# A transformer layer on eight cores: FFN rows quantised by GpSimd, w2's sums on VectorE, ones written first

**Profiler page.** How to read it: one execution, slowest core, us unless ns; L and a number is a source line. 1 busy time by engine, 2 the same in 40 slices (tenths; PEclk the granted TensorE clock), 3 DMA queues, 4 the chain that set the end, 5 groups by cost and what they waited for, 6 DMA issues and landing times.

```text
span 105.1 us, 2112 instructions; the slowest of 8 cores (102.4 to 105.1 us)
## 1 busy us (share of the span) xinstructions
PE 81.6 (78%) x702; PEld 53.6 (51%) x702; DVE 69.2 (66%) x203; ACT 74.0 (70%) x113; POOL 52.6 (50%) x115
## 2 busy tenths in 40 slices
PE   4999999897866988888979989987879326967200
PEld 4997799776423553635425533553537224755100
DVE  2001446974799882207786895477899999999920
ACT  5001012594979999899698998559998999898240
POOL 7802064962256889921272075026440268576760
PEclk9999999999999999999999999999995555589955
DMA  0999962312662212333319600000000000000033
GB/s 15 226 252 241 304 240 59 91 50 86 210 239 75 57 52 78 100 106 56 26 3 142 263 0 0 6 0 0 3 0 0 0 0 0 0 0 0 6 104 102
DMA packets 8654, 8.39 MB, mean 80 GB/s; under 512 B 2241, under 2 KB 7362, under 8 KB 8386
## 3 DMA queue, kind: packets, MB, share of 16 engines
q1 hardware_dynamic: 8642, 8.23, 28.7%
HBM read 5.59 MB, written 0.52 MB: 58 GB/s over the span
## 4 chain that ended last, share of the span: by engine, by line
DVE 35%; PE 33%; issue 13%; ACT 12%; POOL 4%; DVEq 0%; POOLq 0%; ACTq 0%
ACT probs L525 7%; PE pv L761 7%; PE score L661 6%; DVE w_raw L1251 5%; DVE toph L1254 5%; PE misc L774 4%; DVE hz L1243 4%; PE score L703 2%; PE score L829 2%; ACT abs_dump L541 2%; DVE y L1283 2%; DVE stats L1288 2%; PE misc L694 2%; ACT o_raw L531 2%; DVE shared L1269 2%
## 5 line engine op out<-in xcount | busy, mean ns | idle before, releaser
L525 ACT ACTIVATE probs<-score 128x1024 f32<-128x1024 f32 x32 | 31.2, 1040 | 2.4 <-PE score L744 2.3
L761 PE MATMUL pv<-probs,v_cols 128*32 128x256 f32 x256 | 17.1, 385 | 3.4 <-ACT o_raw L531 1.9
L661 PE MATMUL score<-ones_mean 128*128 128x128 f32 x52 | 11.9, 391 | 1.5 <-DVE mean_block L1305 1.5
L661 PEld LDWEIGHTS score<-ones_mean 128*128 128x128 f32 x52 | 10.9, 294 | 2.8 <-DVE mean_block L1305 1.5
L761 PEld LDWEIGHTS pv<-probs,v_cols 128*32 128x32 f32 x256 | 7.0, 109 | 9.9 <-ACT probs L525 4.2
L403 POOL TENSOR_TENSOR rstd<-var,minus_half 128x1 f32<-128x1 f32 x7 | 3.9, 550 | 7.4 <-DVE var L1052 7.1
L744 PE MATMUL score<-q_stack,k_stack 32*128 32x256 f16 x128 | 6.6, 273 | 0.6 <-issue 0.6
L337 POOL TENSOR_TENSOR x_s<-x_s,bo_attn_s 128x256 f32<-128x256 f32 x4 | 3.0, 783 | 6.3 <-ACT bo_attn_s L596 4.9
L424 POOL TENSOR_TENSOR rstd<-var,minus_half 128x2 f32<-128x2 f32 x4 | 2.8, 704 | 6.7 <-DVE var L1192 6.7
L505 ACT COPY v_cols<-score 128x128 f32<-128x128 f32 x8 | 1.8, 284 | 6.1 <-PE score L710 6.1
L844 PE MATMUL score<-eye,shared 128*128 128x128 f16 x24 | 2.7, 264 | 4.3 <-DVE shared L1269 2.8
(11 more groups left out here) (175 smaller groups left out, 212.5 us busy)
## 6 DMA issues: line engine op xcount, KB each, us to landing
w_raw<-w1t SPq DMA_DIRECT2D x1, 1024.0 KB, 10.5
k_stack<-k_parts SPq DMA_DIRECT2D x16, 64.0 KB, 1.9
q_stack<-q_parts SPq DMA_DIRECT2D x16, 64.0 KB, 1.9
w_raw<-w2t SPq DMA_DIRECT2D x1, 1024.0 KB, 6.2
attn_w_s<-attn_w SPq DMA_DIRECT2D x2, 256.0 KB, 4.4
ln_g_s<-ln_g SPq DMA_DIRECT2D x1, 512.0 KB, 5.8
ln_b_s<-ln_b SPq DMA_DIRECT2D x1, 512.0 KB, 6.4
out<-x SPq DMA_DIRECT2D x4, 128.0 KB, 2.2
```

The costliest lines, as they stand in the source:

```text
L525: nc.scalar.activation(probs[n % RING][:, :, :], score[n % SCORE_PAIRS][:, :, :], ACT.Exp, scale=SCALE).then_inc(exped, 1)
L661: nc.tensor.matmul(bank[:, 0:P], ones_mean[:, :], ones_mean[:, :], start=True, stop=True)
L761: last = nc.tensor.matmul(pv[ROWS * i:ROWS * i + ROWS, j // 2, :], v_cols[t][:, half, QUAD * j + i, :], weights, start=(half == 0 and j % ...
```

**Timings so far.**

| what | value |
| --- | --- |
| time, median of 3 runs | 106.91 us (106.62 to 107.26) |
| profiled execution: its time, its span | 106.91 us, 105.1 us |
| spans of the 8 cores | 102.4 to 105.1 us |
| busy share PE, DVE, ACT, POOL | 78%, 66%, 70%, 50% |
| chain that ended last | DVE 35%, PE 33%, issue 13%, ACT 12%, POOL 4% |
| first warm-up products on PE | 1.49 us, for 2.93 us |
| VectorE's bound of tile 3 | 38.93 us, for 0.21 us |

**Computes.**

```python
x = layernorm(x + attn(x))        # masked so that every row takes the mean of the values
x = layernorm(x + xattn(x, ctx))  # 8 heads of 8 channels, rotary, softmax over 256
x = layernorm(x + ffn(x))

def bitlinear158(x, w, b):
    xq = act_quant(rms_norm(x))   # to 8 bits by the row's largest magnitude
    wq = weight_quant(w)          # to -1, 0, 1 by the mean of abs(w)
    return einsum('bsd,od->bso', xq, wq) + b

def ffn(x):                       # 256 -> 1024 -> 256
    h = gelu(silu(bitlinear158(x, w1, b1)))
    h = layer_norm(h, ln_g, ln_b)
    return bitlinear158(h, w2, b2)
```

**Modification.** GpSimd quantises tile 0 of the hidden rows, and tile 1 behind the roots of tiles 2 and 3. VectorE copies the second half of the turned rows of tile 2 also. VectorE takes the two absolute sums of w2, which ScalarE took, and TensorE's totals move from tile 1's first set to just before the turning back of tile 0. The constant ones are written first, and eight warm-up products in place of six start behind them. TensorE multiplies tile 0 by w2 before it turns tile 1, and tile 1 after it turned tile 2.

```diff
@@ GpSimd
+            def quantise_hidden(t):
+                pool.wait_ge(mulh_made, t + 1)
+                for half in range(2):
+                    at = slice(INNER // 2 * half, INNER // 2 * half + INNER // 2)
+                    nc.gpsimd.tensor_scalar(gq[t][:, at], hy[t][:, at], mulh[:, t:t + 1], ROUND16, ALU.mult,
+                                            ALU.add).then_inc(pool_gq_made, 1)
...
+            add_b2(TILES - 1)
+            quantise_hidden(0)
             hidden_mean(2)
-            add_b2(TILES - 1)
             hidden_mean(3)
             hidden_power(2)
             hidden_power(3)
+            quantise_hidden(1)
@@ ScalarE
...
                 after(act, wo_made, t)
+                if t == 0:
+                    act.wait_ge(bo_kept, 1)
+                    act.wait_ge(step_made, 1)
...
-                    if t == 0 and j >= 2:
-                        sum_abs(1, j - 2)
...
             keep_both(0)
-            keep_both(1)
             sum_squares(0)
             sum_squares(1)
             quantise_hidden(QUANTISED_BY_ACT)
+            keep_both(1)
             sum_squares(2)
-            keep_both(2)
+            keep_hidden(2, 0)
             sum_squares(3)
             keep_hidden(3, 0)
@@ TensorE
             def turn_back(t):
                 pe.wait_ge(o_scaled, t + 1)
+                if t == 0:
+                    total_weights()
...
             def total_weights():
 
-                pe.wait_ge(abs_summed, 4)
+                pe.wait_ge(abs_summed, 2)
+                pe.wait_ge(w2_summed, 2)
...
-                if (t, j, late) == (1, 0, True):
+                if (t, j, late) == (1, 1, True):
                     pe.wait_ge(q_turned, 4)
-                    total_weights()
-                if (t, j, late) == (1, 1, True):
-                    pe.wait_ge(step_made, 1)
-                    pe.wait_ge(bo_kept, 1)
                     sum_bounds(2)
...
-            pe.wait_ge(const_made, 8)
-            warm_up(6, score[2][:, 0, :])
+            pe.wait_ge(ones_made, 1)
+            warm_up(8, score[2][:, 0, :])
+            pe.wait_ge(const_made, 7)
             means(0)
...
             turn_hidden(0)
+            down(0)
+            warm_up(6, score[2][:, 1, :])
             turn_hidden(1)
-            down(0)
+            turn_hidden(2)
             down(1)
-            warm_up(4, idle_bank)
-            turn_hidden(2)
             turn_hidden(3)
             down(2)
             down(3)
@@ VectorE
+            def sum_w2(part):
+                dve.wait_ge(w_loaded[1], 16)
+                nc.vector.tensor_reduce(w_abs[:, part, 1:2], w_raw[:, 1, INNER * part:INNER * part + INNER], AX.X, ALU.add,
+                                        apply_absolute_value=True).then_inc(w2_summed, 1)
...
+            def keep_second_half(t):
                 dve.wait_ge(gq_turned, 2 * t + 2)
                 nc.vector.tensor_scalar(gq_t[t][:, KCH // 2:KCH, :].rearrange("p a b -> p (a b)"), turned_half(t, 1),
-                                        -ROUND16, None, ALU.add).then_inc(last_gq_t_kept, 1)
+                                        -ROUND16, None, ALU.add).then_inc(dve_gq_t_kept, 1)
...
+            nc.vector.memset(ones_mean[:, :], 1.0 / (INNER * DIM)).then_inc(ones_made, 1)
             nc.vector.memset(mean_block[:, :], 0.0).then_inc(const_made, 1)
...
             if_wild(dve, dve_wild, 1, lambda: largest_scores(1), calm)
+            sum_w2(0)
+            judge(2)
+            sum_w2(1)
+            scale_o(0)
             weight_steps()
-            judge(2)
-            scale_o(0)
...
             hidden_multiplier(0)
-            quantise_hidden(0)
             hidden_norm(1)
             hidden_multiplier(1)
-            quantise_hidden(1)
             centre_hidden(2)
...
             quantise_hidden(3)
+            keep_second_half(2)
             for t in range(TILES):
                 third_sum(t)
                 third_statistics(t)
                 if t == 0:
-                    keep_last_hidden()
+                    keep_second_half(3)
```

More of the change, by code:

```diff
@@ L50 @@
 QUANTISED_BY_ACT = 2
+TOTALS = 3 * P
 CALM = 64.0
@@ L183, in build @@
         const_made, v_zeroed, eye16_made = sem("const_made"), sem("v_zeroed"), sem("eye16_made")
-        abs_summed, abs_total, step_made, w_round, w_held, w_quant = (
-            sem(n) for n in ("abs_summed", "abs_total", "step_made", "w_round", "w_held", "w_quant"))
+        ones_made = sem("ones_made")
+        abs_summed, step_made, w_round, w_held, w_quant = (
+            sem(n) for n in ("abs_summed", "step_made", "w_round", "w_held", "w_quant"))
         last_u_split, drift3_made, last_var3_made, last_out_made = (
             sem(n) for n in ("last_u_split", "drift3_made", "last_var3_made", "last_out_made"))
-        act_gq_made, last_gq_t_kept = sem("act_gq_made"), sem("last_gq_t_kept")
+        act_gq_made, pool_gq_made, dve_gq_t_kept = sem("act_gq_made"), sem("pool_gq_made"), sem("dve_gq_t_kept")
         b1_split, b1_spread, u_split, eye_b16_made = (sem(n) for n in ("b1_split", "b1_spread", "u_split", "eye_b16_made"))
+        w2_summed = sem("w2_summed")
         bo_spread, bo_attn_kept, bo_kept, x_biased = (
@@ L539, in sum_abs @@
                 act.wait_ge(w_loaded[i], 16)
-                after(act, abs_summed, 2 * i + part)
+                after(act, abs_summed, part)
                 nc.scalar.activation(abs_dump[:, :], w_raw[:, i, INNER * part:INNER * part + INNER], ACT.Abs,
@@ L577, in keep_hidden @@
                 if t == half == 0:
-                    act.wait_ge(const_made, 8)
+                    act.wait_ge(const_made, 7)
                 nc.scalar.activation(gq_t[t][:, KCH // 2 * half:KCH // 2 * half + KCH // 2, :].rearrange("p a b -> p (a b)"),
@@ L785, in project_out @@
                 pe.wait_ge(o_rows_made, t + 1)
+                if t == 0:
+                    pe.wait_ge(step_made, 1)
+                    pe.wait_ge(bo_kept, 1)
                 nc.tensor.matmul(misc[:, 0:DIM], wo_s, o_rows[:, :], start=True, stop=True).then_inc(wo_made, 1)
             def total_weights():
-                pe.wait_ge(abs_summed, 4)
+                pe.wait_ge(abs_summed, 2)
+                pe.wait_ge(w2_summed, 2)
                 for part in range(2):
-                    nc.tensor.matmul(misc[:, PAIRS:PAIRS + 2], ones_mean[:, :], w_abs[:, part, :], start=(part == 0),
+                    nc.tensor.matmul(misc[:, TOTALS:TOTALS + 2], ones_mean[:, :], w_abs[:, part, :], start=(part == 0),
                                      stop=(part == 1))
-                nc.tensor.matmul(misc[:, PAIRS + 2:PAIRS + 3], wo_s, qk_w_s[:, BV:BV + 1], start=True, stop=True).then_inc(abs_total, 1)
+                nc.tensor.matmul(misc[:, TOTALS + 2:TOTALS + 3], wo_s, qk_w_s[:, BV:BV + 1], start=True, stop=True)
             def turn_tokens(t):
@@ L839, in turn_hidden @@
                         pe.wait_ge(act_gq_made, 1)
+                    elif t < QUANTISED_BY_ACT:
+                        pe.wait_ge(pool_gq_made, 2 * t + half + 1)
                     else:
-                        pe.wait_ge(gq_made, 2 * (t - int(t > QUANTISED_BY_ACT)) + half + 1)
+                        pe.wait_ge(gq_made, half + 1)
                     for m in range(KCH // 2):
@@ L847, in down @@
             def down(t):
-                if t < TILES - 1:
+                if t < 2:
                     pe.wait_ge(gq_t_kept, 2 * t + 2)
                 else:
-                    pe.wait_ge(gq_t_kept, 2 * t + 1)
-                    pe.wait_ge(last_gq_t_kept, 1)
+                    pe.wait_ge(gq_t_kept, t + 3)
+                    pe.wait_ge(dve_gq_t_kept, t - 1)
                 if t == 0:
@@ L1154, in weight_steps @@
             def weight_steps():
-                dve.wait_ge(abs_total, 1)
-                nc.vector.tensor_tensor(bo_col[:, :], misc[:, PAIRS + 2:PAIRS + 3], qk_w_s[:, XBO:XBO + 1], ALU.add).then_inc(bo_kept, 1)
-                nc.vector.tensor_scalar(w_step[:, :], misc[:, PAIRS:PAIRS + 2], 1e-5, None, ALU.max).then_inc(step_made, 1)
+                dve.wait_ge(o_back, 1)
+                nc.vector.tensor_tensor(bo_col[:, :], misc[:, TOTALS + 2:TOTALS + 3], qk_w_s[:, XBO:XBO + 1], ALU.add).then_inc(bo_kept, 1)
+                nc.vector.tensor_scalar(w_step[:, :], misc[:, TOTALS:TOTALS + 2], 1e-5, None, ALU.max).then_inc(step_made, 1)
                 dve.wait_ge(step_made, 1)
                 nc.vector.reciprocal(w_inv[:, :], w_step[:, :]).then_inc(step_made, 1)
+            def sum_w2(part):
+                dve.wait_ge(w_loaded[1], 16)
+                nc.vector.tensor_reduce(w_abs[:, part, 1:2], w_raw[:, 1, INNER * part:INNER * part + INNER], AX.X, ALU.add,
+                                        apply_absolute_value=True).then_inc(w2_summed, 1)
             def hold_weights(i, part):
@@ L1270, in quantise_hidden @@
                                             ALU.add).then_inc(gq_made, 1)
-            def keep_last_hidden():
```

(7 more changed lines are left out.)

**Forecast.** VectorE was taken to bound the kernel from 76 us to the end; tail -1.1, attention -0.2 and start +0.3 us summed to -1.0 us, giving 105.8 us, range 104.7 to 107.1 us.

**Effect.** The edit cost 0.7% of the run time.

The changed kernel is slower by 0.7%: 107.97 us median of 7 runs (107.53 to 108.65) beside 107.26 us for the kernel before (median of 7), ratio 1.007 with a 95% interval of 1.0035 to 1.0104. The profiled execution took 107.53 us; its slowest core spans 105.7 us, the eight cores 103.0 to 105.7 us.

The account below looks back on a forecast made before the run.

Parts of the forecast that it names:

- The tail is bound by VectorE, and 1.83 us leave its path: FFN tail from 76 us: four quantising pieces leave VectorE, 1.83 us, one copy of 0.4 us comes; net about 1.1 us.
- GpSimd takes 1.10 us for a tile, as it took when it rounded weights: Tail, GpSimd's quantising: 1.10 us each, from four 128x1024 pieces of the same operation in 4.41 us.
- Tile 0 is ready in time for the means of tile 2: Tail, GpSimd: quantised tile 0 ready near 83.2 us; tile 1 near 90 us instead of 86.4 us.
- ScalarE's last copy ends near 96 us and just serves VectorE: Tail, ScalarE: last copy, before at 96.06 us, should end near 96 us and just serve VectorE's earlier end.
- The attention gains 0.5 us and gives 0.3 us back: Attention: wait ending at 43.28 us ends about 0.5 us earlier; totals on TensorE take 0.3 us; -0.2 in the sum.
- The longer start costs 0.3 us: Start: two more warm-up products of about 0.49 us against a start 0.5 us earlier, about 0.3 us lost.
- the stated sum of -1.0 us: Whole kernel: tail -1.1, attention -0.2, start +0.3 us, together -1.0 us.
- The strongest way to slower, 107.9 us: Late tile 1 holds ScalarE and cold TensorE, last products 2 us later, longer start fully felt; slower at all: 0.12.

**Why the prediction was wrong.**

The main cause of the slowdown: ScalarE's last sum of squares, on which GpSimd's closing row of roots hangs, starts 0.83 to 1.56 us later (29.51 to 30.21 us after the first SiLU, where it was 28.65 to 28.68 us). ScalarE's copies of tile 1's turned rows, which the change moves behind ScalarE's own quantising and so close ahead of that sum, are held by two things at once: GpSimd's quantising of that tile stands still while VectorE reads two SBUF tensors, and TensorE does six idle products at the lower clock before it turns the tile. The same standing still makes VectorE wait 0.84 us for GpSimd's small results, a little under half of the 1.83 us that it was to gain.

The runs show both parts on the stretch from the first SiLU to the last root, 35.46 to 35.49 us before the change and 36.33 to 37.03 us (median 36.53) with it. Freeing GpSimd in the quantising of tile 1 alone, by a first operand of VectorE's normalising of tile 3 from PSUM, gained nearly nothing (36.19 to 36.67 us, median 36.48); moving the idle products alone gained 0.26 us. With the idle products moved and five of VectorE's instructions, the normalising of tiles 1 to 3 and the centring of tiles 2 and 3, reading one operand from PSUM (another tile's numbers) in place of SBUF, the stretch took 34.45 to 34.48 us, 1.0 us less than before the change. Of the 1.81 us between these last two, 0.9 us is gained ahead of ScalarE's quantising, which starts at 23.76 us after the first SiLU in place of a median of 24.67 us, as VectorE no longer waits for GpSimd.

Point by point:

- *The tail is bound by VectorE, and 1.83 us leave its path.* This is the step that failed first. The 1.83 us left VectorE, but VectorE bound the tail only up to tile 2's multiplier, for which ScalarE's quantising waited 0.30 us. Behind it the path already ran over ScalarE's sums and GpSimd's roots. GpSimd's and VectorE's timelines of the kernel before:

```profile
87.76 1.47 POOL L403 TENSOR_TENSOR rstdh<-varh,minus_half 128x1 f32<-128x1 f32 x1
...
96.24 0.19 POOL L397 TENSOR_SCALAR msh<-sumsq 128x1 f32<-128x1 f32 x1 [0.61 <-ACT abs_dump L571]
...
101.28 0.55 POOL L490 TENSOR_TENSOR rstd<-var,minus_half 128x1 f32<-128x1 f32 x1
```

```profile
100.08 0.15 DVE L1392 TENSOR_SCALAR var<-mv 128x1 f32<-128x1 f32 x1
101.86 0.41 DVE L1294 TENSOR_SCALAR x<-y,mv,rstd 128x256 f32<-128x256 f32 x1 [1.62 <-POOL rstd L490]
```

From ScalarE's last sum to the last root GpSimd ran for 5.6 us (96.24 to 101.83 us) with pauses of about 0.1 us only. VectorE's statistics of the four tiles were ready at 96.49, 97.87, 98.96 and 100.23 us, each 1.0 to 1.2 us before GpSimd came to it, so GpSimd did not wait for them, and VectorE waited for GpSimd at the end. The chain of waits has VectorE there: its statistics of tile 3 ended at 100.05 us, within one of GpSimd's pauses, whose next row works on tile 2. The forecast followed the chain and gave ScalarE's sums and GpSimd's roots no term.
- *GpSimd takes 1.10 us for a tile, as it took when it rounded weights.* This term was mis-sized: 2.45 and 2.53 us. The 1.10 us came from a stretch of 4.41 us in which VectorE was busy for about 0.8 us, and from whole rows written back as 32-bit numbers. Beside VectorE's instructions with two SBUF tensors GpSimd waits for their end; with these fed from PSUM a tile, in two halves with 16-bit output, took 1.48 us. The kernel before shows the hold too: the root at 87.76 us took 1.47 us beside VectorE's centring, where others took 0.55 us.
- *Tile 0 is ready in time for the means of tile 2.* It was not: VectorE waited 0.84 us in three pieces for means and a root that GpSimd delivered late, so ScalarE's quantising of tile 2 came only 0.56 us earlier on the slowest core (24.76 us after the first SiLU, 25.32 us before the change).
- *ScalarE's last copy ends near 96 us and just serves VectorE.* It started at 96.76 us. Counted from the first SiLU on the slowest cores, ScalarE's last sum of squares just ahead of it has 0.56 us gained, 0.57 us for one more copy between the quantising and the last sum, 0.79 us of waiting and some 0.1 us of small gaps against it, together 0.9 us later. The order on TensorE, the product of tile 0 with w2 (1.89 us) and six idle products (2.50 us) ahead of the turning of tile 1, was in the diff and got no term.
- *The attention gains 0.5 us and gives 0.3 us back.* The net was near, the pieces were larger: counted from the first exponential, ScalarE's copy came 0.77 us earlier (42.39 - 26.38 us against 43.28 - 26.50 us), and the totals held TensorE from 43.91 to 44.60 us, 0.69 us. From the first exponential to the first SiLU 0.1 us was gained, where the forecast had 0.2 us.
- *The longer start costs 0.3 us.* The first products after the ones did begin earlier and run longer, but the first exponential came at 26.38 us in place of 26.50 us on the slowest cores, and at 23.80 us in place of 24.01 us in the median of eight: no loss is seen. (The term's own numbers, two products of 0.49 us against 0.5 us, give 0.5 us, not 0.3 us; and the stated sum of -1.0 us from 106.91 us gives 105.9 us, not 105.8 us.) With start and attention changed and the tail as before, the kernel was faster, ratio 0.9928 (0.986 to 0.9997).
- *The strongest way to slower, 107.9 us, was GpSimd's late tile 1 holding ScalarE, and a cold TensorE.* GpSimd's late tile and the slow TensorE did hold ScalarE, but that the time came out at 107.97 us is partly luck: the longer start had no part in it, the last products were not the end of the path, and VectorE's waits were not in it.

The hold itself is seen in rows: a 128x1 result that takes 0.19 us (GpSimd's scaled sum of squared deviations) took 1.28 us beside a VectorE instruction of 1.28 us with two SBUF tensors, and 0.19 us beside VectorE instructions that read one of the two from PSUM. The Trainium skill, "SBUF — State Buffer", section "Who interferes with whom", says that VectorE's instruction with two SBUF inputs contends with a GpSimd instruction that reads SBUF, and that one with a single SBUF input outside the two-port modes doesn't; the trace agrees with both, by these numbers.

TensorE's clock in these stretches, from the busy time by stretch of the kernel after (length, busy time of PE, PEld, DVE, ACT and POOL, granted clock, DMA share, GB/s):

```profile
85.00:88.50 3.50, 0.00 (x0) 0.00 (x0) 2.83 (x3) 3.35 (x7) 3.25 (x5) 0.56 0.00 0
88.50:92.30 3.80, 3.79 (x19) 3.37 (x19) 3.66 (x6) 3.38 (x5) 3.52 (x4) 0.50 0.00 0
92.50:94.00 1.50, 1.08 (x18) 0.89 (x16) 1.40 (x4) 1.05 (x2) 1.14 (x5) 1.00 0.00 0
```

The clock fell within the pause of 3.83 us without a product (0.56 on the mean of 85.0 to 88.5 us). TensorE was granted 0.50, the 1.2 GHz level, through the product of tile 0 with w2 (1.89 us) and the idle ones, and 1.00, 2.4 GHz, behind them, where the product of tile 1 took 1.05 us. With the idle products moved into the pause that product took 1.77 to 1.89 us on all eight cores, and the stretch was 0.26 us shorter all the same: the clock behind the idle products was not worth the place they had. No run left them out altogether.

**What to carry to other kernels.**

Take a duration on GpSimd from a stretch in which VectorE does what it will do beside it; next to VectorE's instructions with two SBUF tensors a GpSimd row, even one of a single column, lasted as long as they did. Before work moves off the engine that the chain of waits names, compare when each result was ready with when it was used: here GpSimd's roots behind ScalarE's last sum waited for nothing of VectorE's. Then follow that path through the new order with each engine's program read in sequence. Idle products are work too: put them where the engine waits anyway, and not between two steps of which the second is awaited.

**What was not expected of the hardware.**

VectorE hardly paid for the meeting: its two-tensor instructions of 128x1024 took 1.26 to 1.33 us over all runs and 1.27 to 1.29 us when fed from PSUM, while GpSimd's rows grew from 0.19 to 1.28 us. Two such instructions in a row held GpSimd through both: an addition of 128x256 that took 0.72 us in the kernel before took 2.71 us after the change, from 77.91 us to 80.62 us, across VectorE's rows at 77.57 and 78.77 us.

At the start the longer row of warm-up products did not delay the first exponential, as the products behind it ran faster (four of 128x128 took 0.61 us in place of 1.04 us at about 13.6 us). The trace's clock records of the slowest cores begin with 1.00, the 2.4 GHz level, at 13.76 us after the change and at 14.45 us before it, and the rows ahead of that are slow: in the kernel before four products of 128x256 took 1.91 us at 11.43 us and 1.03 us at 14.66 us. Whether the longer row brought the earlier rise is not shown.

The rise matters for the total as well. In the eight profiled executions the records of eight of the 64 cores begin at 13.7 us or later, and their first exponential came at 26.35 to 26.53 us; 45 cores had 1.00 from 6.8 us or earlier and no fall until then, and theirs came at 23.16 to 24.76 us. In five of the eight executions the slowest core is one of these late ones. These 2 to 3 us are more than the whole effect of the change, so the total of a few executions says less here than the stretch.
